# Interleaving two tiles over the arriving weights, and moving a small network and a bias in a two-layer kernel

### What does this kernel compute?

```python
def layer0(x, c):                       # x: (64, 64, 1024), c: (64, 128)
    y = conv1d(x, W9, groups=4) + (c @ Wc.T)[:, :, None] + bias     # 9 taps: the "context" is c @ Wc.T
    p = softmax(y @ Wr.T); w = top2(p) / top2(p).sum()              # 8 experts of rank 16
    return y @ Wb.T + b_base + 2.0 * einsum(y @ A.T, w, B)
def layer1(x, c):
    att = softmax(gelu(gelu(c @ W0 + b0) @ W1 + b1) @ W2 + b2)      # the small network, 8 kernels
    y = einsum(einsum(att, K), x) + (att @ bias_k)[:, :, None]      # mixed kernels, mixed bias
    g = softmax(y @ Wg.T) - sigmoid(y @ Wt + bt) / 8; w = relu(g) / sum(relu(g))
    return y @ Wb.T + b_base + 2.0 * einsum(y @ A.T, w, B)
x = x + layer0(x, cond)
x = x + layer1(x, cond)
```

### Which lines change?

The loads of the first tile's convolution input and of the conditioning data are issued by ScalarE; the bands and the rest stay on SyncE. GpSimd issues the loads of the small network before it builds its tables. TensorE makes 13 warm-up products where it made 6, and both halves of the context before the pieces. The products of tiles 0 and 1 alternate over the pieces, with the three products of the small network among them; the network uses `mix` and not `gat[0]`. `add_x` waits for x alone; the layer 0 bias is added by a transfer after it, and the copies of the sum (`x1_high`, `x1_low`) for layer 1 wait for that and are made one step later. The mixed bias is now one VectorE product and one matmul, where it was a matmul, a copy, a GpSimd selection and a matmul. In the diff, "..." marks what is left out.

```diff
...
             load_band(0)
-            load_conv(0, 0)
             load_band(1)
-            load_conv(0, 1)
             load_conv(1, 0)
...
         def _(pool):
-            pool.dma_start(cond[:, :], cond_t).then_inc(s_cond, 16)
-
             for e in range(2):
...
                     .then_inc(s_xl_pool, 1)
+
+            for dst, src in ((mlp, mlp_w), (mb2, mlp_b2.partition_broadcast(NB)), (bk, bias_k)):
+                pool.dma_start(dst[:, :], src).then_inc(s_mlp, 16)
             nc.gpsimd.memset(ident[:, :], 0.0).then_inc(s_zero, 1)
...
             nc.gpsimd.memset(aggl[:, :, :], 0.0).then_inc(s_agg0, 1)
-            for dst, src in ((mlp, mlp_w), (mb2, mlp_b2.partition_broadcast(NB)), (bk, bias_k)):
-                pool.dma_start(dst[:, :], src).then_inc(s_mlp, 16)
             pool.dma_start(bthr[:, :], b_thr.partition_broadcast(P)).then_inc(s_bthr, 16)
-            for t in range(TILES):
-                pool.wait_ge(s_x[t], 16)
+            def bias0(t):
+                pool.wait_ge(s_x1, t + 1)
                 pool.dma_start(res[:, t, :], b_l0.partition_broadcast(P), accum_op=ALU.add).then_inc(s_xb[t], 16)
-            pool.wait_ge(s_mlp_act, 5)
-            nc.gpsimd.affine_select(out=diag[:, :, :], in_=brow8[:, :].unsqueeze(1).broadcast_to([NB, NB, CH]),
-                                    compare_op=ALU.is_equal, fill=0.0, base=0, pattern=[[-1, NB], [0, CH]],
-                                    channel_multiplier=1).then_inc(s_diag, 1)
-
-            for t in range(TILES):
-                pool.wait_ge(s_x1, t + 1)
+            def bias1(t):
                 pool.wait_ge(s_x1h, t + 1)
...
                 pool.dma_start(res[:, t, :], b_l1.partition_broadcast(P), accum_op=ALU.add).then_inc(s_x1b[t], 16)
+            bias0(0)
+            bias0(1)
+
+            for t in range(2, TILES):
+                bias1(t - 2)
+                bias0(t)
+            for t in range(2, TILES):
+                bias1(t)
+
         @block.scalar
         def _(act):
+            def load_conv(t, e):
+                g0 = e * GROUPS
+                act.dma_start(xc[:, t % 2, g0:g0 + GROUPS, :], x_conv[t, :, g0:g0 + GROUPS, :])\
+                    .then_inc(s_xc[t][e], 16)
+
             def split_high(p):
...
             def x1_high(t):
-                act.wait_ge(s_x1, t + 1)
+                act.wait_ge(s_xb[t], 16)
                 nc.scalar.activation(x1h[:, t, :], res[:, t, :], ACT.Copy).then_inc(s_x1h, 1)
...
                 act.wait_ge(s_mlp_mm, 1)
-                nc.scalar.activation(h1[:, :], gat[0][:, 0:NB], ACT.Gelu, bias=mb0[:, 0:1]).then_inc(s_mlp_act, 1)
+                nc.scalar.activation(h1[:, :], mix[:, 0:NB], ACT.Gelu, bias=mb0[:, 0:1]).then_inc(s_mlp_act, 1)
             def hidden1():
                 act.wait_ge(s_mlp_mm, 2)
-                nc.scalar.activation(h2[:, :], gat[0][:, 16:16 + NB], ACT.Gelu, bias=mb1[:, 0:1])\
+                nc.scalar.activation(h2[:, :], mix[:, 16:16 + NB], ACT.Gelu, bias=mb1[:, 0:1])\
                     .then_inc(s_mlp_act, 1)
...
                                      scale=S_CONV).then_inc(s_band_h, 1)
+            load_conv(0, 0)
+            act.dma_start(cond[:, :], cond_t).then_inc(s_cond, 16)
+            load_conv(0, 1)
             band_high(0)
...
             split_x(1, 0)
+            high(0, (0,))
             split_x(1, 1)
-            high(0, (0,))
+            high(0, (1,))
             split_high(0)
-            high(0, (1,))
-            for p in range(1, LAYER_PIECES - 1):
+            split_high(1)
+            high(1, (0,))
+            split_high(2)
+            high(1, (1,))
+            for p in range(3, 7):
                 split_high(p)
-            high(1)
-            split_high(LAYER_PIECES - 1)
+            hidden0()
+            split_high(7)
+            split_high(8)
+            hidden1()
             gate_exp(0)
...
             expert_high(0)
-            hidden0()
-            x1_high(0)
-            hidden1()
-            high(2)
             gate_exp(1)
             attention_exp()
+            high(2)
             expert_high(1)
...
             split_x(3, 1)
-            mixed_bias_rows()
             for n in range(2, STEPS):
...
                     gate_exp(n)
-                    if n <= TILES:
-                        x1_high(n - 1)
                     if n == 2:
...
                         split_high(p)
+                    if n <= TILES + 1:
+                        x1_high(n - 2)
                     if n + 1 < STEPS:
...
                         split_high(p)
-                    x1_high(n - 1)
+                    x1_high(n - 2)
                     high(n + 1)
...
                 dve.wait_ge(s_acc, 2 * t + 2)
-                dve.wait_ge(s_xb[t], 16)
+                dve.wait_ge(s_x[t], 16)
                 nc.vector.scalar_tensor_tensor(out=res[:, t, :], in0=acc[t % 2][:, :], scalar=PSUM0,
...
                                       .rearrange("p (t k) -> p t k", t=TILES)).then_inc(s_mlp_dve, 1)
+            def mixed_bias():
+
+                dve.wait_ge(s_mlp_act, 4)
+                nc.vector.tensor_tensor(wbk[:, :, :], bk[:, :].unsqueeze(1).broadcast_to([NK, NB, CH]),
+                                        attt[:, :].unsqueeze(2).broadcast_to([NK, NB, CH]), ALU.mult)\
+                    .then_inc(s_mlp_dve, 1)
+
             def mixed_kernels():
...
             lift(0)
-            input_low(0, (0,))
+            input_low(0)
+            context(1)
             split_low(0)
-            input_low(0, (1,))
-            for p in range(1, 7):
+            lift(1, (0,))
+            split_low(1)
+            lift(1, (1,))
+            split_low(2)
+            input_low(1, (0,))
+            split_low(3)
+            input_low(1, (1,))
+            for p in range(4, 8):
                 split_low(p)
-            lift(1)
-            split_low(7)
-            input_low(1)
+            split_low(8)
             gate0(0)
-            split_low(8)
-            expert_low(0)
-            context(1)
             split_x(2, 0)
             split_x(2, 1)
+            attention_logits()
+            expert_low(0)
+            gate0(1)
             add_x(0)
+            attention()
             lift(2)
-            x1_low(0)
             input_low(2)
-            gate0(1)
-            attention_logits()
-            attention()
             expert_low(1)
...
             split_low(shared_extra[0])
+            mixed_bias()
             split_low(shared_extra[1])
...
                                              start=(k == 0 and i == 0), stop=False)
-            def first_chunks(n, order):
-
-                for k, i in order:
-                    if n == 0 and i == 0:
-                        pe.wait_ge(s_split_h, k + 1)
-                    if n == 0 and i == 1:
-                        pe.wait_ge(s_split_l, k + 1)
-                    if (k, i) == (0, 0):
-                        pe.wait_ge(s_high, 2 * n + 2)
-                    if (k, i) == (0, 2):
-                        pe.wait_ge(s_low, 2 * n + 2)
-                    chunk(n, k, products=(i,))
+            def first(n, k, i, gate=True, base=True):
+
+                if i != 1:
+                    pe.wait_ge(s_split_h, k + 1)
+                else:
+                    pe.wait_ge(s_split_l, k + 1)
+                if (k, i) == (0, 0):
+                    pe.wait_ge(s_high, 2 * n + 2)
+                if (k, i) == (0, 2):
+                    pe.wait_ge(s_low, 2 * n + 2)
+                chunk(n, k, gate, base, products=(i,))
             def experts(n, cols=((0, HALF), (HALF, L))):
...
                                  start=True, stop=True).then_inc(s_mlp_mm, 1)
-            def mixed_bias_rows():
-                pe.wait_ge(s_mlp_act, 4)
-                pe.wait_ge(s_lift, 2 * 3)
-                nc.tensor.matmul(mix[0:NB, HALF:HALF + CH], attt[:, :], bk[:, :], start=True, stop=True)\
-                    .then_inc(s_mlp_mm, 1)
-
             def mixed_bias():
                 pe.wait_ge(s_ones, 1)
-                pe.wait_ge(s_diag, 1)
-                nc.tensor.matmul(mix[:, 0:NB * CH], ones[:, :], diag[:, :, :].rearrange("k b o -> k (b o)"),
+                pe.wait_ge(s_mlp_dve, 7)
+                pe.wait_ge(s_lift, 2 * 3)
+                nc.tensor.matmul(mix[:, 0:NB * CH], ones[:, :], wbk[:, :, :].rearrange("k b o -> k (b o)"),
                                  start=True, stop=True).then_inc(s_mlp_mm, 1)
...
                     nc.tensor.matmul(mix[:, 0:HALF], warm[:, 0:P], warm, start=True, stop=True)
-            warm_up(6)
+            warm_up(13)
             context(0)
             conv(0)
+            context(1)
             conv(1)
-            first_chunks(0, ((0, 0), (0, 1), (1, 0), (0, 2), (2, 0), (1, 2), (2, 2), (1, 1), (3, 0), (3, 2), (2, 1),
-                             (4, 0), (4, 2), (3, 1), (5, 0), (5, 2), (4, 1), (6, 0), (6, 2), (5, 1), (7, 0), (6, 1),
-                             (7, 1), (7, 2)))
```

(79 more changed lines are left out.)

### What did one profiled run look like?

The page is one execution under the profiler, slowest core; times in us unless marked ns, Lnnn a source line. Parts: engine busy times, 40 slices in busy tenths (PEclk is TensorE's granted clock), DMA queues, the critical chain, the costliest instruction groups (busy, mean ns, idle before and its releaser), DMA issues.

```text
span 146.0 us, 2467 instructions; the slowest of 8 cores (143.2 to 146.0 us)
## 1 busy us (share of the span) xinstructions
PE 134.9 (92%) x983; PEld 78.3 (54%) x983; DVE 88.0 (60%) x178; ACT 50.8 (35%) x84; POOL 20.7 (14%) x35
## 2 busy tenths in 40 slices
PE   6559998869994999999999999999999999999993
PEld 2459643326781346384554645746564656465563
DVE  0326887886408869899679859864625361536021
ACT  3335765762304574433067292120103010301000
POOL 2006889001020022320002000200000000000000
PEclk9999999999999599999999999999999999999999
DMA  3999999999999949899230700070300030003022
GB/s 95 233 272 311 329 316 332 319 326 293 259 350 309 245 151 154 229 283 214 42 139 9 135 0 4 0 126 18 146 2 0 0 144 4 2 0 144 0 76 72
DMA packets 7387, 22.21 MB, mean 152 GB/s; under 512 B 928, under 2 KB 1184, under 8 KB 7376
## 3 DMA queue, kind: packets, MB, share of 16 engines
q1 hardware_dynamic: 6048, 17.65, 37.2%
q0 software_dynamic: 1328, 4.40, 15.9%
HBM read 19.96 MB, written 2.10 MB: 151 GB/s over the span
## 4 chain that ended last, share of the span: by engine, by line
PE 66%; DMA 23%; SPq 5%; ACT 1%; DVE 1%; issue 1%; DVEq 0%
PE acc L789 47%; DMA stage<-w_l_dram 8%; DMA res<-b_l_dram 8%; DMA res<-x_dram 7%; PE acc L814 6%; PE gat L783 6%; PE mix L861 4%; SPq L261 2%; SPq L254 2%; PE mix L844 2%; DVE res L618 1%; SPq L268 1%; ACT w L361 1%; PE mix L913 1%; PE gat L824 1%
## 5 line engine op out<-in xcount | busy, mean ns | idle before, releaser
L789 PE MATMUL acc<-w,ah 128*128 128x512 f16 (+2 forms) x272 | 70.3, 372 | 0.0
L789 PE MATMUL acc<-w,al 128*128 128x512 f16 (+2 forms) x136 | 40.6, 370 | 0.0
L789 PEld LDWEIGHTS acc<-w,ah 128*128 128x128 f16 x272 | 24.7, 99 | 21.8 <-issue 2.1
L499 DVE SCALAR_TENSOR_TENSOR w<-stage,w 128x1160 f16<-128x1160 f32 (+1 forms) x16 | 21.7, 1379 | 2.8 <-ACT w L361 2.7
L361 ACT ACTIVATE w<-stage 128x1160 f16<-128x1160 f32 (+1 forms) x16 | 18.4, 1167 | 5.2 <-DMA stage<-w_l_dram 5.2
L789 PEld LDWEIGHTS acc<-w,al 128*128 128x128 f16 x136 | 12.8, 99 | 13.3 <-issue 0.8
L783 PE MATMUL gat<-w,ah 128*128 128x136 f16 (+1 forms) x128 | 16.5, 223 | 2.5 <-ACT w L361 1.3
L376 ACT ACTIVATE ah<-act 128x512 f16<-128x512 f32 x16 | 9.4, 626 | 25.2 <-DVE act L532 20.6
L783 PEld LDWEIGHTS gat<-w,ah 128*128 128x128 f16 x128 | 10.9, 98 | 9.9 <-ACT w L361 4.4
L844 PE MATMUL mix<-band,xp 128*128 128x128 f16 x192 | 13.4, 238 | 1.5 <-ACT band L441 1.5
L844 PEld LDWEIGHTS mix<-band,xp 128*128 128x128 f16 x192 | 13.0, 109 | 2.0 <-ACT band L441 1.7
(11 more groups left out here) (110 smaller groups left out, 132.1 us busy)
## 6 DMA issues: line engine op xcount, KB each, us to landing
stage<-w_l_dram SPq DMA_DIRECT2D x8, 580.5 KB, 12.6
stage<-w_l_dram SPq DMA_DIRECT2D x8, 580.0 KB, 11.5
res<-b_l_dram POOLq DMA_DIRECT2D x8, 512.0 KB, 9.5
xc<-x_conv_dram SPq DMA_DIRECT2D x8, 258.0 KB, 8.8
res<-x_dram SPq DMA_DIRECT2D x4, 512.0 KB, 18.8
out_dram<-res SPq DMA_DIRECT2D x7, 256.0 KB, 2.1
stage<-lora_b_dram SPq DMA_DIRECT2D x2, 512.0 KB, 6.4
toep<-conv_w_dram SPq DMA_DIRECT2D x2, 256.0 KB, 5.0
```

The costliest lines, as they stand in the source:

```text
L499: return nc.vector.scalar_tensor_tensor(out=dst, in0=full, scalar=scale, in1=high, op0=ALU.mult, op1=ALU.subtract).then_inc(done, 1)
L789: nc.tensor.matmul(sums(n, c0, c1), operand(n, a, k), w[:, k, b, c0:c1], start=(k == 0 and i == 0), stop=False)
```

### What were the times without the change?

| | before |
|---|---|
| median of 3 runs | 147.46 us |
| profiled execution, its own time | 148.01 us |
| its span, slowest core (7) | 146.0 us |
| spans of the 8 cores | 143.2 to 146.0 us |
| TensorE (PE) busy | 134.9 us, 92% |
| VectorE (DVE) busy | 88.0 us, 60% |
| ScalarE (ACT) busy | 50.8 us, 35% |
| DMA share, 10 to 45 us | 0.94 to 1.03 |
| granted clock, 45 to 50 us | 0.74 |

### What happened to the run time?

Faster: a run takes 3.1% less time than it did.

The changed kernel takes 142.81 us (median of 4 runs) where the kernel before takes 147.43: ratio 0.9687, 95% interval 0.9648 to 0.9727, 4.6 us faster. One run of 163.96 us, with two cores of one die at a granted clock of 0.83, is left out of the ratio. The profiled execution took 142.69 us, its slowest core, core 4, spans 140.9 us, and the eight cores 136.6 to 140.9.

What follows compares the result with a forecast made beforehand. TensorE was taken to bound the kernel almost everywhere, busy 134.9 of 146.0 us. Terms 2.5 + 1.9 + 1.7 + 0.5 - 0.8 = 5.8 us off 147.46 gave 141.7 us, between 139.8 and 144.3.

Steps and rivals of the forecast that it cites:

- The second context: Before the pieces: its 1.00 us moves into time in which TensorE waits for the band, counted as half a microsecond gained.
- The gaps between pieces: TensorE's waits for halves of layer 0's pieces, 1.3 and 1.2 us: tile 1's products fill them, 2.5 us gained.
- The pause before the second hidden layer: TensorE's wait behind the bias transfer: network runs ahead of the bias, sum no longer waits for it, 1.9 us gained.
- the clock behind it: Halved clock after that pause, 12 products in 4.38 us against 2.70 later: without the pause it should hold, 1.7 us gained.
- Seven more warm-ups: At the start: they fill time in which TensorE waits for the band, at 2.74 us for six; no gain counted.
- New waits: Among the pieces: two ScalarE table loads between pieces 6 and 8, and competing low halves of tile 1, 0.8 us lost.
- The way to the other side: Late bias transfers hold ScalarE's copy of the sum, TensorE stops at two or three steps' starts: 148.5 us; slower 5%.

### Why was the prediction right, and where it missed?

**The direction and the time.** 141.7 us was predicted, in a range of 139.8 to 144.3; 142.81 was measured. For the stretch behind the first weights the mechanism was right; for the start it was not. That the gain (5.8 us forecast, 4.6 measured) is only a little too high is in part luck: by the profiles the first stretch gave 2.2 us more than forecast, and the start cost 3.4 us where the forecast had allowed 0.5.

**The main cause.** The kernel is faster because TensorE, once it has its first weights, no longer stops. From the first product on a piece to the end the slowest core took 129.55 us before and 121.05 after, 8.5 us less. Two parts of the change carry most of it. With the bias transfer put back ahead of the sum the kernel took 146.49 us, a ratio to the kernel before of 0.9815 against 0.9615 and 0.9687 for the changed kernel in two groups of runs: 1.9 to 2.9 us. With the convolution input and the conditioning data loaded from the queues of before and the two tiles not interleaved, it took 144.31 us (0.9711); with the same loads and the interleaving, 141.06 (0.947): 3.6 us. The second context, 1.00 us, only left this stretch for an earlier one.

**The gaps between pieces.** 2.5 us were forecast and the waits were indeed all gone: the slowest core shows none on a piece. Taken out alone, the interleaving is worth 1.2 to 1.5 us by the trace at the changed kernel's late start, and 3.6 us by the ratios where the first product starts at 14 to 17 us, part of it through the clock (0.66 in a 5 us window behind the waits).

**The pause before the second hidden layer, and the clock behind it.** 1.9 + 1.7 us were forecast for the two. Both are gone: the granted clock, 0.74 between 45 and 50 us before, is 1.00 there after. The transfer is what held the chain up: put back, with the network early, it costs 1.9 to 2.9 us: TensorE waits for 1.0, 2.3 and 1.5 us on the slowest core where the changed kernel does not wait. No slow clock follows (a granted clock of 1.00 from 40 to 80 us), so this run prices the pauses and not the clock's 1.7 us; that these went with the pause at the hidden layer is read from the traces before and after alone. The early network alone wasn't tried, so its own share stays open.

**The step that failed: the start.** The prediction let the new work ahead of the pieces fall into time in which TensorE waits for the second half of the convolution's weights (the second band), and counted half a microsecond gained for the second context. It took for granted that the band comes when it came before, and that the context falls into the wait. Neither holds: on the slowest core the first product on a piece starts at 19.85 us and not at 16.45, 3.4 us lost. Of these, 1.89 are the band's lateness, 0.44 the convolution's slower products, and 1.07 the second context, which stands behind the wait and not in it: its 1.00 us was moved and not saved. The cause of the lateness, and of the wait and the slow clock that slow the products behind it, is the second load queue. With the convolution input and the conditioning data loaded from the queues of before, and nothing else altered, the copy of the second band starts at 7.19 to 9.01 us on seven cores and not at 9.06 to 10.85, the first product starts at 14.20 to 17.10 us on them (14.89 to 19.85 on the eight cores with two queues), and the kernel takes 141.06 us, a ratio of 0.947 (0.9429 to 0.9512) against 0.9687 (0.9648 to 0.9727): 2.1 to 3.2 us. The band's load is issued earlier with two queues than with one, and lands later; what shares the time with it are the 584 KB that ScalarE's queue now moves beside it. That is the only difference between the two kernels, though which of its three loads matters was not separated. The Trainium skill, "DMA: Bandwidth & Descriptors", section "Queues, rings and completion order", says that a DMA engine goes round robin between the queues that have work, packet by packet. By that rule a load at the head of one queue does not hold the engines for itself, the second band has to share with ScalarE's loads, and the order of landing in this trace agrees. Which packets went first was not seen.

**The clock at the start.** The late band cost twice. On the slowest core TensorE stood still for 3.73 us, the granted clock was then 0.50, 1.2 GHz, and 44 convolution products took 4.88 us, where a core of the same execution with a wait of 1.55 us took 2.91. The Trainium skill, "TensorE: Matmul & The Clock Gate", section "What's actually happening", calls the slow clock the default, which activity lifts. The trace agrees in that both stretches for which the profile shows a slow clock on the slowest cores, before and after, follow a wait of TensorE. Seven more warm-ups did not prevent it here: they end at 6.6 us, before the wait. With six of them the kernel took 143.9 us, ratio 0.9667, no measurable difference. What they are worth when the band is not late was not tried; with the loads on the queues of before, the 92 convolution products took 2.91 + 2.85 us on core 0, where the kernel before, with six warm-ups, needed 7.07 on its slowest core.

**New waits.** 0.8 us were set against the gain, for table loads on ScalarE and for low halves of tile 1. The table loads came (1.28 us each, at 29.05 and 33.36 us), but no waits: interleaved, TensorE had enough products in hand, and on the slowest core it did not wait once from 11.43 us to its last product. The terms for the stretch from the first product on a piece to the end therefore came to 2.5 + 1.9 + 1.7 + 1.0 - 0.8 = 6.3 us, and 8.5 was measured. Without the 0.8, 1.4 us are missing from the forecast, and the trace of the kernel before shows where they were. 0.3 us is the small matmul of the mixed bias that the change drops. The rest is a cost that the list of waits leaves out: two products of 512 columns take 0.59 us but are followed by the next 0.44 us after their start when nothing is waited for, so each wait adds 0.15 us to its own length, as here in the kernel before, at the longest wait for a half of a piece:

```profile
28.56 0.59 PE L789 MATMUL acc<-w,ah 128*128 128x512 f16 x2
29.00 0.22 PE L783 MATMUL gat<-w,ah 128*128 128x136 f16 x1
29.05 0.59 PE L789 MATMUL acc<-w,ah 128*128 128x512 f16 x2
30.84 0.23 PE L783 MATMUL gat<-w,ah 128*128 128x136 f16 x1 [1.19 <-DVE w L499]
```

Seven waits (five and one for halves of pieces, one for the hidden layer) make 1.1 us. This is an estimate, as the profile models the ends of products, but 4.4 + 1.1 + 1.7 + 1.0 + 0.3 = 8.5.

**The way to the other side.** The forecast named one way to a slower kernel. That late bias transfers would hold up ScalarE's copies of the sum, and with them the next tile's high halves, for 148.5 us: this did not happen. The copy of tile 0's sum starts at 56.79 us, 13.8 us after the sum ended, one step later in ScalarE's queue than before, and ScalarE never waits for the bias after 40 us; a transfer of it landed in 6.0 us (median of the page), 9.5 before.

### What carries over to other kernels?

Where pieces arrive more slowly than one tile can use them up, a second tile's products in the gaps are worth the waits and the clock that falls behind them; but count the gap from the time at which the first product can really start. A transfer that only adds a constant belongs behind what waits for the sum, not ahead of it. A second load queue adds little bandwidth where the transfer engines are busy already (5 to 10 us: 238 GB/s at a share of 0.99 before, 249 at 0.98 after): it changes who lands first, so what TensorE needs next should have the engines to itself. Work meant to fill a wait must stand ahead of that wait in the queue. And a list of waits understates what they cost: here each took 0.15 us more than its length.

### What did the runs show of the hardware?

- A load issued earlier landed later once another queue was busy beside it: on the slowest core with two queues the bands were issued at 0.74 us and right behind it, and took 4.2 and 9.3 us to land, where before the second was issued at 2.10 us and they took 3.3 and 6.7 us.
- A wait of 3.7 us at the start was followed by a granted clock of 0.50; after 1.55 us at the same place the clock stayed at 1.00, and after 2.2 us it was 1.00 on one core (one queue) and 0.73 on another (two queues), and after 2.84 us it was 1.00 on one more.
- The profile's clock can miss a slow stretch at the start: on core 7 of the kernel before it reads 1.00 from 5 to 10 us, while the eight products of the first context took 1.97 us, 1.00 after 13 warm-ups; and on three cores with six warm-ups and two queues the 44 convolution products took 4.88 us, as on the slowest core at 0.50, with the clock again read as 1.00. The durations of the products decide.
- The same program on all 8 cores had its first product start between 14.89 and 19.85 us within one execution, and the cores' ends, 136.6 to 140.9 us, follow that: the time of the slowest core was settled before its first weights were used.
- The kernel before, unaltered, took 147.43, 149.06 and 148.83 us in three groups of runs, the last two on different chips: 1%, as much as some of the effects above, which is why they are given as ratios.
